# All 16 blocks of a five-engine kernel written out straight, in place of loops over blocks

## The diff under test

Every `Fori` over blocks becomes a Python loop while the program is built, so each engine's instruction stream holds all 16 blocks one after the other. The steps, their order and the buffers are the same; the block number is now a constant, and so are all semaphore targets and DRAM addresses that depend on it. There are no branches back and no register arithmetic on the block number.

```diff
@@ SyncE @@
             body(0, 1, first=True)
-            with sp.Fori(0, NBLOCKS - 2) as f:
-                body(f + 1, f + 2)
+            for i in range(1, NBLOCKS - 1):
+                body(i, i + 1)
             body(NBLOCKS - 1, 0)
@@ TensorE @@
             pe.sem_inc(ring_filled, NR)
-            with pe.Fori(0, NBLOCKS // 2) as j:
-                body(j * 2)
-                body(j * 2 + 1)
+            for i in range(NBLOCKS):
+                body(i)
@@ ScalarE @@
-            with act.Fori(0, NBLOCKS) as j:
-                body(j)
+            for i in range(NBLOCKS):
+                body(i)
@@ GpSimd @@
-            with pool.Fori(0, NBLOCKS) as i:
+            for i in range(NBLOCKS):
                 for s in POOL_STEPS:
@@ VectorE @@
             body(0, first=True)
-            with dve.Fori(0, NBLK - 1) as j:
-                body(j + 1)
+            for i in range(1, NBLK):
+                body(i)
             start_sequence()
-            with dve.Fori(0, NBLK) as j:
-                body(j + NBLK)
+            for i in range(NBLK, NBLOCKS):
+                body(i)
             final_sum(NBLOCKS)
```

## The computation

```python
xn = layernorm(x)                                   # x: (2, 2048, 512)
# mixer
z, xs, B, C, dt = split(xn @ in_proj_w)             # 1024, 1024, 64, 64, 16
xs = silu(causal_conv1d(xs, conv_weight, conv_bias))  # 4 taps
k, q = elu(B) + 1, elu(C) + 1
a = exp(-softplus(dt + dt_bias) * exp(A_log))       # per position and head, 16 heads of 64
y = ssd_chunked(q, k, xs, a) + D_param * xs         # decayed causal attention, state over the sequence
y = y * rsqrt(mean(y * y) + 1e-6) * norm_scale * silu(z)
m = y @ out_proj_w
# feed-forward
g = fwht(xn * SU_ug) / 64
hdn = silu(g @ W_gate.T * s_gate) * (g @ W_up.T * s_up)   # 2048 wide
f = (fwht(hdn * SU_dp) / 64) @ W_down.T * s_down
out = x + m + f
```

## Baseline

| | before |
|---|---|
| time, median of 3 runs | 1882.31 us (1881.05 to 1886.1) |
| span of the profiled execution | 1883.3 us |
| instructions in the profile | 40159 |
| TensorE matmul (PE) busy | 1808.6 us, 96% |
| TensorE weight load (PEld) busy | 1244.5 us, 66% |
| VectorE (DVE) busy | 1387.9 us, 74% |
| ScalarE (ACT) busy | 1228.6 us, 65% |
| GpSimd (POOL) busy | 308.9 us, 16% |
| mean granted TensorE clock | 0.991 |
| instruction-fetch DMA queues | 146 packets, 2.25 MB |

### Profiler output for the unedited kernel

How to read it: one execution, slowest core, us unless ns; L and a number is a source line. 1 busy time by engine, 2 the same in 40 slices (tenths; PEclk the granted TensorE clock), 3 DMA queues, 4 the chain that set the end, 5 groups by cost and what they waited for, 6 DMA issues and landing times.

```text
span 1883.3 us, 40159 instructions
## 1 busy us (share of the span) xinstructions
PE 1808.6 (96%) x13745; PEld 1244.5 (66%) x13746; DVE 1387.9 (74%) x2859; ACT 1228.6 (65%) x2583; POOL 308.9 (16%) x270
## 2 busy tenths in 40 slices
PE   5779999999999999999999999999999999999998
PEld 2346767576776767576766768677675757666674
DVE  6986867768585877758585877858686786848686
ACT  7957848476665848566574848556583857658483
POOL 0000202112030202103030211203020211203020
PEclk9989999999999999999999999999999999999999
DMA  8212122221312222121312222121312312131222
GB/s 320 71 65 57 47 57 80 46 71 34 79 43 75 62 57 79 32 71 44 81 46 58 79 46 74 37 72 46 88 49 57 79 32 82 34 80 46 61 75 57
DMA packets 217544, 125.60 MB, mean 67 GB/s; under 512 B 179662, under 2 KB 180790, under 8 KB 216886
## 3 DMA queue, kind: packets, MB, share of 16 engines
q1 hardware_dynamic: 216870, 122.30, 24.0%
q10 hardware_dynamic: 528, 1.05, 0.2%
HBM read 72.18 MB, written 8.65 MB: 43 GB/s over the span
## 4 chain that ended last, share of the span: by engine, by line
PE 80%; DVE 10%; issue 3%; DVEq 2%; SPq 2%; ACT 1%; DMA 1%; ACTq 0%
PE bank L912 78%; SPq L873 1%; DVE pair L228 1%; DVE pair L230 1%; DVEq L1287 1%; DVE wi L666 1%; DVEq L1312 1%; DVE v L1289 1%; DVE Mx L1271 1%; DVE wug L624 1%; PE bank L728 0%; PE bank L732 0%; DMA wi<-n_L_attn_out_proj_w_dram 0%; PE bank L729 0%; DVE pair L223 0%
## 5 line engine op out<-in xcount | busy, mean ns | idle before, releaser
L912 PE MATMUL bank<-pair,wug 128*128 128x256 f16 x6144 | 699.8, 273 | 0.0
L912 PEld LDWEIGHTS bank<-pair,wug 128*128 128x128 f16 x6144 | 596.3, 98 | 90.3 <-issue 3.4
L912 PE MATMUL bank<-wd,h 128*128 128x512 f16 x1536 | 360.4, 379 | 1.8 <-DVE h L1244 1.6
L1186 POOL TENSOR_TENSOR state<-state,dec 128x512 f32<-128x512 f32 x64 | 80.0, 1260 | 1104.1 <-ACT neg L1101 830.7
L1233 DVE SCALAR_TENSOR_TENSOR pair<-pair,conv 128x256 f32<-128x256 f32 x384 | 180.1, 513 | 105.5 <-ACT pair L1049 94.8
L912 PEld LDWEIGHTS bank<-wd,h 128*128 128x128 f16 x1536 | 148.0, 98 | 165.4 <-DVE h L1244 5.1
L912 PE MATMUL bank<-wi,pair 128*128 128x512 f16 (+1 forms) x1152 | 200.3, 328 | 3.6 <-DVEq L1346 3.0
L912 PE MATMUL bank<-pair,wi 128*128 128x256 f16 x1536 | 183.8, 282 | 18.9 <-issue 18.9
L912 PEld LDWEIGHTS bank<-pair,wi 128*128 128x128 f16 x1536 | 154.7, 101 | 41.9 <-issue 20.1
L1115 ACT ACTIVATE Mx<-Mx,cs_own 128x128 f32<-128x128 f32 x512 | 162.2, 387 | 6.3 <-DMA Mx<-cs_rows 5.9
L912 PEld LDWEIGHTS bank<-wi,pair 128*128 128x128 f16 x1152 | 99.6, 98 | 100.0 <-DVEq L1346 3.8
(11 more groups left out here) (253 smaller groups left out, 2716.0 us busy)
## 6 DMA issues: line engine op xcount, KB each, us to landing
Mx<-cs_rows SPq DMA_DIRECT2D x128, 256.0 KB, 3.6
pair<-in_L_attn_u_dram SPq DMA_DIRECT2D x17, 512.0 KB, 3.3
Mx<-in_L_attn_u_dram SPq DMA_DIRECT2D x16, 512.0 KB, 3.6
out_dram<-Mx SPq DMA_DIRECT2D x16, 512.0 KB, 2.8
big<-in_L_ffn_W_down_dram SPq DMA_DIRECT2D x2, 2048.0 KB, 16.8
wug<-in_L_attn_in_proj_w_dram SPq DMA_DIRECT2D x2, 2048.0 KB, 12.6
pair<-in_L_ffn_W_gate_dram SPq DMA_DIRECT2D x4, 1024.0 KB, 5.3
pair<-in_L_ffn_W_up_dram SPq DMA_DIRECT2D x3, 1024.0 KB, 15.5
```

Source lines behind the costliest of these rows:

```text
L912: ins = nc.tensor.matmul(out, lhsT, rhs, start=first and n == 0, stop=last and n == len(pairs) - 1)
L1186: pool.tensor_tensor(half, half, bcast(dec3[:, 2, c, 8 * hf:8 * hf + 8], HD), ALU.mult).then_inc(state_faded, 1)
```

## A guess before measuring

The prediction took TensorE to set the time in the main part: 1882.3 - 18.9 = 1863.4 us, up to 1865.2 us with waits for the transposed input. It predicted 1863.6 us, 8 times in 10 between 1860 and 1868.

## Measured

New time over old: 0.9827, so faster.

| | before | after |
|---|---|---|
| time, median | 1883.03 us (1881.05 to 1886.1, 4 runs) | 1849.45 us (1847.66 to 1850.39, 4 runs) |
| ratio | | 0.9827, 95% interval 0.9805 to 0.985 |
| span of the profiled execution | 1883.3 us | 1848.4 us |
| mean granted TensorE clock | 0.991 | 0.996 |
| TensorE busy | 1808.6 us | 1796.3 us |

What follows compares the result with a forecast made beforehand.

Steps and rivals of the forecast that it cites:

- The gaps come from the backward branch: TensorE's seven gaps, 25 matmuls into a new turn, were put down to unfetched instructions after backward branches; straight code removes all.
- The seven gaps are worth 18.9 us, since that is their idle time: TensorE's seven gaps in the main part, 2.7 us each, were to save 18.9 us in all.
- What the other engines save is off the path and worth nothing: Branches and register arithmetic saved by the other engines at block boundaries were to bring nothing, as TensorE sets the time.
- Up to 1.8 us of waits for the transposed input may take the gaps' place: At seven more block boundaries TensorE could each show about 0.25 us of waiting for transposed input, 1.8 us together.

## Afterwards

### Why the forecast had the right cause and half the size

The forecast was 1863.6 us, 8 times in 10 between 1860 and 1868 us; measured were 1849.45 us. The direction and the cause that it named held, and its size was 19 us in place of 33.6.

**Main cause of the outcome.** TensorE sets the time. In a loop it stops seven times, in the middle of a product, 25 matmuls behind each backward branch, until the next 16 KB of its instructions have been fetched (18.9 us), and behind six of these stops it runs at 1.2 GHz for a while (about 10 us). With TensorE's program alone written out, no such stop and no low clock was left from `cs` of block 0 on, and the kernel took 0.9879 of the time before: about 23 us less by this ratio, 28.5 of 34.9 us between the profiled executions. The rest is VectorE's loop, in which operations follow each other more slowly, so that TensorE waits for VectorE's results (4.7 us over 15 blocks): with VectorE written out as well the ratio was 0.9844, against 0.9827 for all five, which is the same within the intervals.

**"The gaps come from the backward branch": right.** With one block per turn in place of two they rose from 7 to 15; written out, there are none. The Trainium skill, "Runtime: NRT & Kernel Launch", section "Instruction fetch mechanics", says that a taken branch breaks the sequential prefetch and, where its target is not among the pages held, forces a fetch of it, in blocks of 16 KiB. The traces agree: 129 fetch packets of 16 KB with TensorE looped, 109 with it written out, and no stop in 16 straight blocks.

**"The seven gaps are worth 18.9 us, since that is their idle time": the step that failed.** It took the idle time for the whole price and left out what the idle time does to the clock. In the kernel before, 47 matmuls behind a gap took 6.96 us, and after the change 48 take 5.40 us, about 1.7 us more for each of six gaps: 6 x 1.7 = 10 us. The seven passages with a gap took 29.9 us longer before than after, so this is what the term should have been. That the idle time causes it was shown without any branch: a pause of 2.5 us put into the straight kernel at the same places lowered the clock in four of seven cases, and from the first block to the last cost 25.2 us, which is 7 x 2.66 us of pause and 4 x 1.65 us of clock. The Trainium skill, "TensorE: Matmul & The Clock Gate", Part 1, describes such a fall to 1.2 GHz when TensorE has been idle; here the runs show it for gaps of 2.5 to 2.9 us, in six of seven cases. The hint was in the profile before the change. Two blocks between gaps took 210.70 us with the granted clock at 1.00 and 212.03 us where it was 0.99, and after the change two blocks take 209.8 us.

**"What the other engines save is off the path and worth nothing": wrong.** With TensorE left looped and the other four written out, the kernel still took only 0.9903 of the time before, some 18 us less. Most of that is the length of the gaps: SyncE issued the 512 KB load of the residual earlier (at one branch at 584.08 in place of 586.67 us), so at five of seven branches TensorE's fetch was no longer held up by it, and TensorE's idle times without a named cause fell from 18.9 to 9.7 us. Moving that one load earlier in the looped kernel, and nothing else, gave 0.9907: gaps of 7.5 us in all and a granted clock of 1.00 over the 15 blocks, against 0.99. So the meeting of a load and an instruction fetch made about 17.5 us of the time before, half as much as the whole change brings. Another part is VectorE's. In its loop many operations came about 0.07 us later behind the one before than written out, and TensorE waited for its results: with TensorE alone written out the 15 blocks took 4.7 us more than with VectorE written out too. The last block is longer as well by 1.5 us (101.9 us from its `cs` to the end before, 100.4 us after, and 100.5 us with only TensorE and VectorE written out); it is not VectorE's alone, since with the residual loaded earlier and VectorE looped it took 99.5 us. A sign of it was among the waits of TensorE before the change, where a busy share of 74% hides it:

```profile
PE bank L912 <- DVE h L1244: 1.6, 5, 0.4
```

**"Up to 1.8 us of waits for the transposed input may take the gaps' place": did not happen.** After the change no such wait is left; the transposes come earlier as well (at the end of one block the last was issued 4.3 us ahead of TensorE's next block, 3.4 us before the change).

**The account.** From `cs`, an early product of a block, in block 0 to `cs` of block 15 the kernel before took 1607.96 us and after 1573.45 us, 34.5 us less. Of these, 29.9 us lay in the seven passages with a gap, from the start of a block to its `cs` (13.90 us before and 9.36 us after at one of them). They are 18.9 us of gaps as listed; 1.2 us more, as the modelled end of the matmul ahead reaches about 0.17 us into each; and 9.8 us of clock. The other 4.6 us are short waits, only partly listed. The kernel with TensorE alone written out still had 4.7 us of them, and with VectorE written out too there were none. The busy time alone misleads here: it fell by 13.5 us (1586.95 to 1573.45), and with the early load, where the clock is at 1.00, it is still 3.7 us above the straight kernel's, since modelled ends cover a part of every wait. Outside this stretch, the last block gave 1.5 us, the preparation 0.5 us, and the first 11 us of the main part took back 1.6 us, since the clock there happened to fall after the change (from its start to `cs` of block 0 it took 11.6 us, 10.0 before). Together these are the 34.9 us between the profiled executions.

**What stays open.** Why the clock fell behind the long gaps six times in seven, and behind the pauses four times in seven, is not settled; the length alone doesn't tell it, as the seven pauses were alike to 0.01 us. It differs between runs as well: among 28 more runs of the kernel before, one took 1872.3 us at a mean granted clock of 0.995 and another 1884.6 us at 0.989. Which engine's loop delayed SyncE's load was not tried by itself, and neither was the register arithmetic of VectorE's waits apart from the rest of its loop.

### What to carry to other kernels

Where TensorE sets the time, put a price on each of its pauses by the matmuls behind it, not by the idle time alone: compare the same group of matmuls behind a pause and elsewhere, and read the granted clock there. Write out TensorE's program where its loop body is refetched at each turn, or, where the loop has to stay, keep large loads away from its backward branch. An engine at 75% busy with its results consumed step by step is not off the path: small delays ahead of each of its operations (here 0.07 us) show up once the larger stops are gone.

### What the runs showed of the hardware that was not expected

- A backward branch of TensorE has no fixed price: 0.8 to 2.9 us of idle time at the same instruction, by where a 512 KB load stood in the DMA queues (at one branch the second 16 KB packet of instructions began at 589.95 us, as the load's last packet ended). TensorE went on 2.2 to 2.7 us after this packet began.
- A pause of 2.5 us is enough to drop TensorE from 2.4 to 1.2 GHz, but doesn't always: four times in seven. It then costs about 1.65 us more.
- Doubling the backward branches, from 7 to 15, cost only 0.36% (interval 0.12% to 0.59%), as the gaps were shorter and mostly kept the clock.
- In VectorE's loop, an operation that waits on a target computed from a register came 0.86 us after the one before, and 0.78 us after it in straight code.
